# Layer-0 attention with relative positions: how the band's bias corners are added on TensorE, and how the relative scores reach their slanted tables

## The edit

A block of the table becomes 256 columns wide instead of 192. The two corner products load 128 columns of the table as weights instead of 32, and write all 128 partitions of the scores; the columns beyond the corner are zero for the queries concerned, so they add zero. The relative scores stay compact in SBUF, 41 a block, and the write to HBM places each block's 41 values as a piece of its own (82 bytes); the gaps stay as they were zeroed once at the start. The buffer of the relative scores is no longer cleared.

```diff
-TBLK = 192
+TBLK = 256
 TROW = 16 * TBLK + 144
...
-        rsb = pr.sbuf(ps, "b_rsb", [128, 2 * NT * TBLK], BF16)
+        rsb = pr.sbuf(ps, "b_rsb", [128, 2 * NT * NREL], BF16)
...
                         s.dma_start(out=AP(d["h_t"].ap().tensor, (i * 2 + h) * 128 * TROW + 12,
-                                           [[TROW + 1, 128], [1, NT * TBLK]]),
-                                    in_=rsb[:, h * NT * TBLK:(h + 1) * NT * TBLK]).then_inc(t_wr, 16)
+                                           [[TROW + 1, 128], [TBLK, NT], [1, NREL]]),
+                                    in_=rsb[:, h * NT * NREL:(h + 1) * NT * NREL].rearrange("p (b r) -> p b r", r=NREL)
+                                    ).then_inc(t_wr, 16)
...
                             elif b == ci + 1:
-                                ins = pe.matmul(s_[96:128, c:c + 32], tb[:, base:base + 32], t["ident"][:, 0:32],
-                                                start=False, stop=False, skip_group_check=True, tile_position=(0, 96))
+                                ins = pe.matmul(s_[:, c:c + 32], tb[:, base - 96:base + 32], t["ident"][:, 0:32],
+                                                start=False, stop=False, skip_group_check=True)
                             else:
-                                ins = pe.matmul(s_[0:32, c + 96:c + 128], tb[:, base + 160:base + 192],
-                                                t["ident"][:, 96:128], start=False, stop=False, skip_group_check=True,
-                                                tile_position=(0, 0))
+                                ins = pe.matmul(s_[:, c + 96:c + 128], tb[:, base + 160:base + 288],
+                                                t["ident"][:, 96:128], start=False, stop=False, skip_group_check=True)
...
-                    v.tensor_copy(AP(rsb, n * 8 * TBLK, [[2 * NT * TBLK, 128], [TBLK, 8], [1, NREL]]),
-                                  AP(rp, 0, [[512, 128], [NREL, 8], [1, NREL]])).then_inc(r_ev, 1)
+                    v.tensor_copy(rsb[:, n * 8 * NREL:(n + 1) * 8 * NREL], rp[:, 0:8 * NREL]).then_inc(r_ev, 1)
...
-                    v.tensor_copy(rsc[P % 2][:], AP(rsb, 40, [[2 * NT * TBLK, 128], [TBLK, 2 * NT]]))
+                    v.tensor_copy(rsc[P % 2][:], AP(rsb, 40, [[2 * NT * NREL, 128], [NREL, 2 * NT]]))
...
-                v.memset(rsb[:].bitcast(F32), 0.0)
-                v.drain()
```

More of the change, by code:

```diff
@@ L263, in sp_prog @@
                     for h in range(2):
-                        s.dma_start(out=d["h_t"].ap()[par, h].rearrange("p (a b) -> p a b", a=3), in_=AP(zz, 0, [[ABROW // 2, 128], [0, 3], [1, TROW // 3]])).then_inc(c_bg, 16)
+                        s.dma_start(out=d["h_t"].ap()[par, h].rearrange("p (a b) -> p a b", a=5),
+                                    in_=AP(zz, 0, [[ABROW // 2, 128], [0, 5], [1, TROW // 5]])).then_inc(c_bg, 16)
                     s.dma_start(out=d["h_ab"].ap()[par].rearrange("p (a b) -> p a b", a=2),
```

## What the kernel has to compute

```python
xn = _layernorm(x, axis=-1)
# _L0_attn_ref, on xn: S = 2048, HD = 64, MAX_REL = 20
idx = jnp.clip(pos[None, :] - pos[:, None], -MAX_REL, MAX_REL) + MAX_REL
rk2 = rel_k[idx]
rv2 = rel_v[idx]
attn1 = jnp.einsum('bhqd,bhkd->bhqk', q, k)
attn2 = jnp.einsum('bhqd,qkd->bhqk', q, rk2)
attn = jax.nn.softmax((attn1 + attn2) / scale, axis=-1)
w1 = jnp.einsum('bhqk,bhkd->bhqd', attn, v)
w2 = jnp.einsum('bhqk,qkd->bhqd', attn, rv2)
x = (w1 + w2).transpose(0, 2, 1, 3).reshape(B, S, E)
```

## Baseline

| | us |
|---|---|
| time, median of 3 runs (4537.74 to 4610.15) | 4561.61 |
| profiled execution, span of the slowest core | 4607.8 |
| TensorE busy | 3888.6 |
| VectorE busy | 2307.9 |
| ScalarE busy | 2185.6 |
| memset of `b_rsb` at the start of the attention phase | 2.62 |
| `h_t<-b_rsb`, 768 KB an issue, issue to landing, median | 9.9 |
| `b_t<-h_t`, 768 KB an issue, issue to landing, median | 6.9 |
| `b_ab<-h_strip`, 192 KB an issue in pieces of 96 bytes, issue to landing, median | 10.7 |

### One profiled run, no edit

One profiled execution on the slowest core, in us unless ns is written; L12 is line 12 of the kernel. 1 busy time (PEld: TensorE's weight loads), 2 busy tenths in 40 slices (PEclk: granted clock), 3 DMA queues, 4 the chain that ended last, 5 costly groups with the idle time before them and its releaser, 6 DMA issues. The chain is left out here.

```text
span 4607.8 us, 71740 instructions; the slowest of 8 cores (4475.7 to 4607.8 us)
## 1 busy us (share of the span) xinstructions
PE 3888.6 (84%) x22707; PEld 1720.6 (37%) x22970; DVE 2307.9 (50%) x3904; ACT 2185.6 (47%) x2464; POOL 635.3 (14%) x801
## 2 busy tenths in 40 slices
PE   2888689999999992695778666879999999999999
PEld 1333233333333331242333233324444444444444
DVE  3555356666665652566856286623433433333333
ACT  2666388888888882112545355532222222222222
POOL 1000111222212220003353134410000000000000
PEclk8999799999999996897869796889999999988889
DMA  9777645656556555476112220123101101101010
GB/s 203 242 238 228 214 147 177 209 170 204 170 186 179 183 159 148 134 232 163 73 29 55 91 78 24 46 69 138 44 24 44 44 24 44 44 23 33 23 35 21
DMA packets 289186, 529.20 MB, mean 115 GB/s; under 512 B 102168, under 2 KB 193304, under 8 KB 273560
## 3 DMA queue, kind: packets, MB, share of 16 engines
q1 hardware_dynamic: 257080, 397.71, 27.6%
q0 software_dynamic: 31744, 126.89, 9.7%
HBM read 359.96 MB, written 178.20 MB: 117 GB/s over the span
## 5 line engine op out<-in xcount | busy, mean ns | idle before, releaser
L881 ACT ACTIVATE b_ex<-b_sc 128x1024 bf16<-128x1024 f32 x1024 | 1007.9, 1023 | 162.0 <-PE b_sc L784 68.3
L807 PE MATMUL b_oo<-b_ex,b_v 128*128 128x512 bf16 (+8 forms) x2384 | 605.3, 344 | 39.1 <-issue 17.3
L1996 PE MATMUL g_pgu<-g_wg,g_xq 128*128 128x512 fp8e4 x2048 | 514.3, 397 | 21.8 <-DMA g_wu<-h_wu 17.8
L2097 DVE TENSOR_TENSOR g_gu<-g_pgu,g_sg 128x512 f32<-128x512 f32 x256 | 176.8, 691 | 702.6 <-PE g_pgu L1996 702.4
L1996 PE MATMUL g_pgu<-g_wu,g_xq 128*128 128x512 fp8e4 x2048 | 514.0, 397 | 0.3 <-DVE g_gu L2097 0.3
L2058 ACT ACTIVATE g_sg<-g_pgu,g_sga 128x512 f32<-128x512 f32 x256 | 175.8, 687 | 689.1 <-PE g_pgu L1996 687.0
L2024 PE MATMUL g_pd<-g_wd,g_hT 128*128 128x512 fp8e4 x2048 | 476.8, 397 | 1.0 <-DVE g_hT L2075 1.0
L768 PE MATMUL b_sc<-b_q,b_k 64*128 64x512 bf16 (+3 forms) x2432 | 410.1, 355 | 37.2 <-DVE b_t L898 28.0
L624 POOL COPY b_strip<-b_ex 128x320 bf16<-128x320 bf16 (+2 forms) x352 | 190.6, 542 | 899.6 <-ACT b_ex L881 866.5
L1996 PEld LDWEIGHTS g_pgu<-g_wu,g_xq 128*128 128x128 bf16 x2048 | 207.3, 101 | 265.4 <-issue 95.2
L2024 PEld LDWEIGHTS g_pd<-g_wd,g_hT 128*128 128x128 bf16 x2048 | 207.2, 101 | 265.2 <-issue 94.7
(11 more groups left out here) (229 smaller groups left out, 5565.4 us busy)
## 6 DMA issues: line engine op xcount, KB each, us to landing
h_t<-b_rsb SPq DMA_DIRECT2D x32, 768.0 KB, 9.9
b_t<-h_t SPq DMA_DIRECT2D x32, 768.0 KB, 6.9
a_x<-x SPq DMA_DIRECT2D x32, 512.0 KB, 8.6
q_w<-wg POOLq DMA_DIRECT2D x16, 1024.0 KB, 7.7
h_qk<-a_qk SPq DMA_DIRECT2D x64, 256.0 KB, 5.3
h_v<-a_v SPq DMA_DIRECT2D x16, 1024.0 KB, 15.6
q_w<-wu POOLq DMA_DIRECT2D x16, 1024.0 KB, 7.0
q_w<-wd POOLq DMA_DIRECT2D x16, 1024.0 KB, 7.7
```

What stands on the lines that cost most here:

```text
L807: ins = pe.matmul(o_[:, a:b], tab[:, ci * 192 + 64 * h:ci * 192 + 64 * h + 128], ex[u % NA][:, h * 512 + a:h * 512 + b], start=(v % 16 == ...
L881: a.activation(ex[u % NA][:], sc[u % 2][:], AT.Exp, scale=0.125).then_inc(ex_ok, 1)
L1996: ins = pe.matmul(pgu[bank][:], xqT[G % 2][:, k * 512 + r * 128:k * 512 + (r + 1) * 128], w_[:, k * INNER + c * 512:k * INNER + (c + 1) * ...
L2097: v.tensor_tensor(gu[:, c * 512:(c + 1) * 512], pgu[(2 * n + 1) % 4][:], sg[n % 3][:], ALU.mult).then_inc(gu_ok, 1)
```

## Forecast, written ahead of the run

TensorE's corner products were taken to hold back ScalarE in units near the diagonal. From 4561.6 us, less 27 (corners), less 3 (memset), plus 8 (path through HBM), came about 4540 us, range 4490 to 4595.

## On the chip

Slower: a run takes 7.1% more time than it did.

The changed kernel took 4901.9 us in the median of four runs (4862.5 to 5036.9), against 4585.9 us for the kernel before in its four (4537.7 to 4662.6). In some executions the cores of one die show a lower granted clock and take some per cent longer, so every ratio here compares only executions without that. The ratio is 1.0706, 95% interval 1.0635 to 1.0777: slower by 7%, some 320 us.

A forecast was written before the change was run, and what follows sets the result against it.

The forecast's parts named there:

- TensorE holds ScalarE back at the corners: Layer-0 attention, units near the diagonal: ScalarE's exponentials wait for the corner products, 110 us of its 162.0 us idle.
- the cost of changing the tile: Corner products in layer-0 attention: switching to the 32-column tile and back; avoiding it saves 0.12 us per two-corner unit.
- comes off the end almost one for one, 27 us: Corner time saved in layer-0 attention shortens the kernel nearly equally: 224 two-corner units x 0.12 us = 27 us.
- the slack of that path: Table write, read-back through HBM and fill in layer-0 attention: about 1.7 us spare between read-back landing and fill.
- The write by pieces costs 0.5 us a pair, 8 us in all: Table's path through HBM: smaller write in 82-byte pieces against a longer read-back, charged 0.5 us a pair, 8 us total.
- The longer read-back, put at 2 us: Read of the table back from HBM: grows by a third, estimated at about 2 us more.
- The strongest way to the slow side: Table write: pieces land some 5 us later, VectorE waits, 15 pairs x 5 us less 30 us gain; 4607 us.

The follow-up runs named there:

- at half: The changed kernel writing only every other block's piece, 1,024 pieces of 82 bytes for each head; ratio to the kernel before 1.0294 (1.0243 to 1.0344).

## Review

### Why the prediction was wrong

The main cause of the 7% is the way the table is written: 2,048 pieces of 82 bytes a head that begin and end at odd places in HBM. While they are under way, transfers of the core and of its neighbouring core are slow (4,096-byte packets of core 4 took 359 ns in the mean instead of 204), and ScalarE of core 4 ends up idle for 494.0 instead of 163.9 us. With the same number of pieces made 128 bytes long and begun at multiples of 256 bytes, everything else of the change left in place, the kernel took 0.9967 of the time before (0.9933 to 1.0000). With the pieces put alone into the kernel before, its fastest run took 4802 us against 4517, a ratio of 1.063.

Point by point:

- *TensorE holds ScalarE back at the corners (110 us of idle time, 68.3 and 41.7 us on the two corner lines).* True as a reading of the row, but incomplete. The line that ends a wait is the last product of a tile, whatever stopped TensorE before it. Split by length, the 41.7 us are 150 waits of at most 0.4 us, which corners can explain. The 68.3 us are 77 waits of up to 5.2 us, longer than any corner product; in them TensorE itself stood, and that core's waits for DMAs are a likely part of it (26.2 us for the read of the strips, the exponentials near the diagonal, and 15.1 us for the table).
- *A full-width corner saves the cost of changing the tile, 0.12 us in a unit with two corners and nothing in one with four.* The direction held, and the size was larger: first diagonal product to next weight load went from 0.36 to 0.15 us with two corners, and from 0.36 to 0.20 us with four. The Trainium skill, "TensorEngine Tiling (Array Packing)", section "Key Properties", says that a change of tiling mode drains the engine; the trace agrees in that the time fell to these numbers once the mode no longer changed.
- *That comes off the end almost one for one, 27 us.* This failed. With the corners alone changed, the ratio was 0.9999 (0.9977 to 1.0020), which leaves no room for 27 us. The short waits on one corner fell from 41.7 to some 22 us, and the wait of VectorE's fills for the table's read-back rose, from 12 to 28 us on the eight cores to 26 to 47. The forecast put the slack of that path at 1.7 us from one pair; over the phase the fills already waited in 6 to 13 of the 16 pairs, so a shorter pair mostly moved the wait.
- *The write by pieces costs 0.5 us a pair, 8 us in all.* This is the step that made the prediction wrong. The fills' wait for the read-back rose by 160 us on core 4, 10 us a pair. From the write's issue to the read-back's issue it took 20.6 us in one pair, where the kernel before took 11.8 on that core. The 0.5 us set fewer bytes against a longer read-back, and no row had a price for a write in small pieces. The nearest row, a read in pieces of 96 bytes that lands in 10.7 us, says nothing of such a write. The longer read-back, put at 2 us, was the small part: it landed in 7.2 us instead of 7.0.
- *The strongest way to the slow side: pieces that land 5 us later, 75 us of waits, 4607 us.* Right in kind and too small. The pieces did land 6.3 us later (16.1 instead of 9.8 us on core 4), but the waits grew by 328 us. It priced only the chain of the core itself, and left out that the issue of the write takes 6.6 instead of 0.8 us. It missed the second wait, 168 us, for a read that the diff doesn't touch: TensorE's wait for the strips, whose read stands behind loads of q, k and v, slowed by the neighbour's pieces. With pieces written to a scratch tensor that nobody waits for, the kernel still took 1.0237 of the time before (1.0206 to 1.0267).

The Trainium skill, "DMA: Bandwidth & Descriptors", section "Specifications", puts the smallest transfer at line rate at 512 bytes, with read-modify-write below it. Here that is not the line that counts: pieces of 594 bytes still cost 4.5%, and aligned pieces of 128 bytes cost nothing. The Trainium skill, "Collectives: The Full Stack", section "Rules for kernel authors", asks for 32-byte alignment of buffers to prevent a read-modify-write; the aligned pieces fit that, and no run shows the mechanism.

Left open: whether start, length or row pitch of the aligned pieces matters most, what it is that gets slow for both cores, whether the lower granted clock of TensorE in the phase (0.85 instead of 0.98 from 1100 to 1400 us on core 4) costs anything beyond the waits, and the 0.8% between the pieces alone and the whole change.

### What to carry to other kernels

Price a DMA write by its pieces and where they begin and end, not by its bytes: five times fewer bytes in ragged pieces (beginning and ending at odd places) landed later here, in 16.1 instead of 9.8 us, and they slowed other transfers of the core and its neighbour. When a wait grows on a transfer that the change doesn't touch, look at what the neighbouring core is writing at that time. And before counting a faster engine's time as gained, ask which path has no slack left: here VectorE already waited for the read-back in 6 to 13 of 16 pairs, and the 27 us expected from the corners did not appear at the end.

### What the runs showed of the hardware that I had not expected

- Ragged writes slow others far beyond their share: 4,096-byte packets went from 204 to 359 ns in the mean from 800 to 1600 us on core 4, and to 886 ns in a stretch in which the neighbour's pieces were under way and the core moved 42 GB/s.
- The effect crosses cores, in pairs (0 and 1, 2 and 3, 4 and 5, 6 and 7). With the pieces written to a scratch tensor beside the long rows, the same long-row write landed in 10.4 us on core 7 and 16.3 us on core 6.
- The cores of a pair fell into a fixed rhythm: cores 4 and 5 wrote their pieces some 48 us apart in a pair time of 97 us, so that from the fifth pair on each core's pieces met the other's loads at the start of a pair.
- 128-byte aligned pieces took 13.8 ns each, 82-byte ragged ones 54.6 ns at full number and 19.9 ns at half: between these two kernels the recorded time of one rose with their number.
